# Order of ScalarE's work within a unit: the copies between turning and weighing ahead of the next unit's exponentials

## The edit

In the list of steps the exp of the next unit moves from right behind turn to behind the steps between, and so stands right ahead of pv. TensorE, VectorE, GpSimd and SyncE take no part in the step exp, so their instructions keep their order; ScalarE's are reordered.

```diff
@@ -141,9 +141,9 @@
             if begun:
                 order.append(("fill", units[n + 1]))
             order.append(("turn", u))
-            if begun:
-                order.append(("exp", units[n + 1]))
         order += between
+        if u and begun:
+            order.append(("exp", units[n + 1]))
         if u:
             order.append(("pv", u))
     return order
```

## The program it belongs to

```python
# first attention, 4 heads of 16
content_score = einsum('bshd,bthd->bhst', q + u_bias, k)
pos_score = rel_shift(einsum('bshd,thd->bhst', q + v_bias, p))
attn = softmax((content_score + pos_score) / sqrt(D), axis=-1)
h = h + einsum('bhst,bthd->bshd', attn, v).reshape(B, S, D) @ Wout + bout
# second, causal, 8 heads of 64
q = (x @ Wq).reshape(b, n, HEADS, DIM) * DIM ** (-0.5)
kv_scores, indices = _pk(x, Wq_pk, pk_keys)       # two top-16 of 64, then top-16 of their sums, softmax
k = einsum('bnhk,bnhkd->bnhd', kv_scores, keys_table[ind])
v = einsum('bnhk,bnhkd->bnhd', kv_scores, values_table[ind])
attn = softmax(where(causal, einsum('bihd,bjhd->bhij', q, k), neg), axis=-1)
h = h + einsum('bhij,bjhd->bhid', attn, v).transpose(0, 2, 1, 3).reshape(b, n, HEADS * DIM) @ Wo
```

## The kernel as it stood

| | before |
|---|---|
| time, median of 3 (lowest to highest) | 6694.37 us (6689.61 to 6697.68) |
| time of the profiled execution | 6688.44 us |
| its span | 6686.4 us |
| TensorE matmul busy | 5209.3 us (78%) |
| VectorE busy | 4559.3 us (68%) |
| GpSimd busy | 4412.8 us (66%) |
| ScalarE busy | 2781.5 us (42%) |
| mean granted TensorE clock | 0.861 |
| chain that ended last, by engine | PE 33%, POOL 24%, DVE 15%, issue 14%, ACT 7%, DVE queue 5% |

### One profiled run, no edit

How to read it: one execution, slowest core, us unless ns; L and a number is a source line. 1 busy time by engine, 2 the same in 40 slices (tenths; PEclk the granted TensorE clock), 3 DMA queues, 4 the chain that set the end, 5 groups by cost and what they waited for, 6 DMA issues and landing times.

```text
span 6686.4 us, 150729 instructions
## 1 busy us (share of the span) xinstructions
PE 5209.3 (78%) x47144; PEld 4055.7 (61%) x47144; DVE 4559.3 (68%) x16861; ACT 2781.5 (42%) x8051; POOL 4412.8 (66%) x4629
## 2 busy tenths in 40 slices
PE   5557777888887777888788777888888787788877
PEld 1235666666665666666666556666666666666656
DVE  1367777777766777777677677777776677777752
ACT  0023344444444434444444343444444444444434
POOL 0007777776666677777666677777766677777774
PEclk8667888988998878888899888888988877898988
DMA  5213323323232333332222323332322232332331
GB/s 105 51 25 86 99 80 92 94 79 89 78 89 72 86 89 86 93 89 81 80 84 73 87 79 92 93 85 85 95 74 73 83 93 79 92 93 82 88 91 49
DMA packets 298019, 554.00 MB, mean 83 GB/s; under 512 B 115573, under 2 KB 119669, under 8 KB 296693
## 3 DMA queue, kind: packets, MB, share of 16 engines
q0 software_dynamic: 149024, 308.58, 17.6%
q1 hardware_dynamic: 148214, 235.64, 11.6%
HBM read 535.73 MB, written 8.13 MB: 81 GB/s over the span
## 4 chain that ended last, share of the span: by engine, by line
PE 33%; POOL 24%; DVE 15%; issue 14%; ACT 7%; DVEq 5%; DMA 1%; SPq 0%; ACTq 0%; POOLq 0%
POOL union L508 24%; PE ps L761 6%; PE ps L656 5%; PE ps L628 4%; ACT union L856 4%; PE ps L611 3%; PE ps L780 2%; DVE rowpart L1094 2%; PE ps L640 2%; DVEq L1097 2%; PE ps L535 2%; PE ps L801 1%; PE ps L746 1%; PE ps L624 1%; DVE scratch_v L1169 1%
## 5 line engine op out<-in xcount | busy, mean ns | idle before, releaser
L508 POOL DMA_INDIRECT union<-in_kv,index x4608 | 4399.1, 955 | 1887.4 <-issue 1616.9
L864 ACT ACTIVATE union<-ps 128x512 f32<-128x512 f32 (+3 forms) x1344 | 676.7, 551 | 1460.3 <-PE ps L640 1453.4
L856 ACT ACTIVATE union<-ps,rowmax 128x512 f32<-128x512 f32 (+3 forms) x1344 | 850.2, 645 | 663.8 <-DVE rowmax L1098 455.3
L1094 DVE TENSOR_REDUCE rowpart<-ps 128x1 f32<-128x512 f32 (+3 forms) x1216 | 729.3, 643 | 232.5 <-PE ps L628 194.8
L656 PE MATMUL ps<-union,v 128*64 128x128 f32 (+1 forms) x9600 | 649.6, 320 | 244.8 <-ACT spread L894 187.6
L640 PEld LDWEIGHTS ps<-ident,union 128*128 128x128 f32 x4800 | 590.1, 147 | 284.7 <-issue 278.8
L746 PE MATMUL ps<-union 64*128 64x128 f32 x6144 | 504.1, 308 | 315.5 <-ACT union L864 129.0
L761 PE MATMUL ps<-spread,union 128*128 128x128 f32 x6144 | 720.8, 279 | 0.7 <-DMA union<-in_kvd 0.5
L761 PEld LDWEIGHTS ps<-spread,union 128*128 128x128 f32 x6144 | 709.2, 195 | 3.6 <-issue 2.1
L656 PEld LDWEIGHTS ps<-union,v 128*64 128x64 f32 (+1 forms) x9600 | 463.2, 134 | 370.5 <-ACT spread L894 216.7
L746 PEld LDWEIGHTS ps<-union 64*128 64x128 f32 x6144 | 434.1, 210 | 394.7 <-issue 394.6
(11 more groups left out here) (182 smaller groups left out, 7381.2 us busy)
## 6 DMA issues: line engine op xcount, KB each, us to landing
union<-in_kvd SPq DMA_DIRECT2D x768, 256.0 KB
union<-in_kv,index POOLq DMA_INDIRECT x4608
union<-in_x SPq DMA_DIRECT2D x4, 2048.0 KB, 13.2
union<-in_x SPq DMA_DIRECT2D x4, 1920.0 KB, 21.9
rot<-in_c_rot SPq DMA_DIRECT2D x48, 128.0 KB
xt<-xT_scratch SPq DMA_DIRECT2D x48, 32.2 KB
h_scratch<-kT POOLq DMA_DIRECT2D x4, 384.0 KB, 12.7
xT_scratch<-kT POOLq DMA_DIRECT2D x4, 384.0 KB, 3.5
```

The source lines that it names most:

```text
L508: pool.indirect_dma_start(rows[n % RING][:, s, :], None, a["kv"], bass.IndirectOffsetOnAxis(index[t % 2][:, at:at + 1], 0),).then_inc(gath ...
L856: act.activation(probs[i][:, g * BANK:g * BANK + w], S_ps[:, bank * BANK:bank * BANK + w], ACT.Exp, bias=rowmax[:, i:i + 1], accum_out=tot ...
L864: act.activation(probsT[:, g * BANK:g * BANK + w], bank[:, 0:w], ACT.Copy).then_inc(turned_kept, 1)
L1094: ins = dve.tensor_reduce(rowmax[:, i:i + 1] if len(blocks) == 1 else rowpart[:, i, n:n + 1], S_ps[:, c:c + columns_of(u, g)], AX.X, ALU.m ...
```

## A guess before measuring

Nearly saturated GpSimd gathers and a loop of TensorE, VectorE and ScalarE were taken to bound the kernel together. Half of 404 us, 200 us, less 100 us gave 100 us: from 6,694 to 6,590 us, between 6,460 and 6,710 us.

## Timing with the edit

Faster: a run takes 2.9% less time than it did.

| | before | after |
|---|---|---|
| time, median (lowest to highest) | 6691.99 us (6674.77 to 6697.68), 4 runs | 6496.61 us (6493.48 to 6501.67), 4 runs |
| ratio to before, 95% interval | | 0.9711 (0.9695 to 0.9728) |
| span of the profiled execution | 6686.4 us | 6499.7 us |
| TensorE matmul busy | 5209.3 us | 5079.1 us |
| VectorE, ScalarE busy | 4559.3, 2781.5 us | 4553.4, 2764.9 us |

The kernel became 195 us faster, 2.9%. No work was taken away: every engine executes as many instructions as before. The busy time of VectorE, ScalarE and GpSimd hardly moves; that of TensorE falls by 130 us with the same 47,144 matmuls. The spans lie 187 us apart, so TensorE's idle time fell by only 57 us.

The account below looks back on a forecast made before the run.

Parts of the forecast that it names:

- the main mechanism: In ScalarE's order: copies go out as soon as TensorE has made them, and weighing runs beside the exponentials.
- The gathers as a ceiling: At GpSimd: gathers with issue make about 5,780 us; without any of their 269 us the kernel still takes over 6,400 us.
- The removed wait, "404 us in 211 waits": TensorE ahead of weighing, waiting for the spread copy: 217 + 188 = 404 us, half counted as on the path.
- The debit of 100 us: At the next scores, in units with the long table product: waits for exponentials, 96 units at 1 us, about 100 us.
- The sum: Whole kernel: 200 us gained less 100 us lost, so 100 us; from 6,694 us to 6,590 us.
- The earlier hand-back of gathered rows: At the mix copy: gathered rows are freed one to three exponentials earlier, at 645 ns each.
- The rival, a wait at the next scores that replaces the removed one: At next scores: maxima slip 1 us in over a third of 576 units; about 6,780 us; slower 0.20.

## Looking back

### Why the prediction was right, and which of its steps were not

It forecast 6590 us, between 6460 and 6710 us, and faster at 0.72. Measured: 6496.61 us, inside the range. The direction, the main mechanism (copies that no longer stand behind exponentials) and the cap held. The sizes of its terms did not, and one credit that it named, the earlier hand-back of rows, was no cause. That the time came out inside the range is in part luck: two errors of its sum worked against each other, as told below.

**The main cause.** In the old order ScalarE's copies of the work between turning and weighing stood behind the next unit's exponentials, and those behind row maxima that VectorE had yet to deliver. TensorE ran out of rotating PSUM banks and stood. TensorE's waits for these copies, added over its matmul rows from the first scores on, were 620 us before and 134 us after (without the copies of the turning itself); its waits for exponentials rose from 115 to 361 us, those for gathered rows from 228 to 420 us. So its idle time fell by only 57 us; the other 130 us of the 187 us between the spans are matmuls that took less time at a higher granted clock. What the new order is worth when the gathers don't stand in the way is shown by the two kernels with half of them left out: 6549.4 us in the old order, 6112.76 us in the new one, 437 us less, of which 256 us are again shorter matmuls. No run held the clock fixed, so how far the removed waits alone would have gone is open. In the full kernel 195 us show, because GpSimd's gathers then set the pace.

**The gathers as a ceiling: right.** The prediction said that the gathers with their issue take about 5,780 us, and that the kernel would take over 6,400 us without any of the 269 us that GpSimd stood for rows to be handed back. After the change 70 us of those are left, and the rise of TensorE's wait for gathered rows from 228 to 420 us shows who waits for whom. The Trainium skill, "Perfetto Trace Analysis", section "What 'DMA-bound' means", names this kind of limit: the issuing engine's track is one row of DMA slices, and what they show is the making of descriptors. The trace agrees as far as it shows: 4,608 gathers of 955 ns on GpSimd, mostly 0.30 us apart, while the DMA engines were 31% busy between 700 and 6300 us. What a gather's slice holds is the page's word.

**The removed wait, "404 us in 211 waits": wrong.** The prediction added two rows, 217 us of the weight load and 188 us of the matmul, as if they were different waits. They are the same stalls seen on TensorE's two queues; one of them in the timeline of the kernel before reads

```profile
3623.79 1.29 PEld L656 LDWEIGHTS ps<-union,v 128*64 128x64 f32 x24 [1.87 <-ACT spread L894]
3623.80 1.53 PE L656 MATMUL ps<-union,v 128*64 128x128 f32 x24 [1.69 <-ACT spread L894]
```

So this wait was about 200 us. The step missed in the other direction as well: it looked only ahead of weighing, while TensorE also stood for these copies at the build (L746), the mix (L780) and the output projection (L801), and only 233 of the 620 us lay ahead of weighing.

**The debit of 100 us: mis-sized.** The prediction took off 1 us for each of the 96 units with the long table product, where TensorE would wait for the delayed exponentials at its next scores. With the exponentials put back into the shade of that product the kernel took 6489.18 us, 7 us less than the changed kernel, with overlapping intervals. TensorE does wait some 60 us more for exponentials through these units, but the kernel's end doesn't move with them: in this run its wait for gathered rows was 487 us instead of 420. Of the 246 us more that TensorE waits for exponentials the other 185 us stayed, so they belong to the other units, which the debit left out. What they would cost with the gathers out of the way was not tried.

**The sum: mis-sized for these two reasons.** Half of 404 less 100 gave 100 us; measured were 195 us. With the wait counted once, the same working is half of 188 less 100 and gives no gain at all, so the double count happened to stand in for the waits that were left out. Nor did the sum hold anything for the clock: the same matmuls took 130 us less of TensorE.

**The earlier hand-back of gathered rows: not a cause.** The prediction counted it on the credit side. With the hand-back alone put back behind the exponentials the kernel took 6504.83 us, 0.9714 (0.969 to 0.9738) of before, against 0.9711 for the change as it is. In the units that hold a hand-back the whole change, copies and all, was worth 51 us; the early hand-back by itself, in the old order of copies, was not tried. GpSimd's wait is shorter because TensorE comes to the mix sooner, not because ScalarE reports it sooner.

**The rival, a wait at the next scores that replaces the removed one: real and too small.** TensorE's wait for exponentials did rise, by 246 us, but the wait for copies fell by 486 us. The 6,780 us that the prediction gave it don't follow from its terms: 1 us in a third of the 576 units is 192 us, which makes 6,886 us, or 6,790 us if half of it counts.

**Why half of the change is worth less than half.** With the change only in the units that have a mix, the kernel took 6642.86 us, only in the others 6667.28 us: 51 and 27 us, together 78 of 195. Where a unit kept the old order, TensorE's waits roughly doubled in the first of these kernels (for the build behind the projection's copy from 86 to 163 us, at the output projection from 63 to 129 us). It got ahead in one unit and stood in the next.

### What to carry to other kernels

An engine that serves two others in order should do first what is ready: copies that TensorE waits for ahead of work that waits for a third engine's result, so long as the delayed work has slack. Look for it where the waiting engine's releaser is a short copy that stands right behind work with a wait of its own, and change all units of the loop at once: here half of them gave far less than half of the gain. Before a sum is made from waits, take only one of TensorE's two queues, and work out how far the next limit lies: here it let 195 of 437 us through.

### What the runs showed of the hardware

The clock was part of the gain, and no term of the prediction. In the kernel before, behind a stall of 2.49 us, the granted clock was 0.64 on average over 4.7 us, and 32 mix matmuls took 1.93 us; with the stall cut to 0.48 us it was 1.00 (2.4 GHz) there and the same 32 took 1.08 us. The changed kernel has its fall a little later, behind the 2.30 us of waiting for exponentials. Both falls come a little after the matmuls have started again; first the kernel before, then the changed one:

```profile
3604.30:3605.00 0.70, 0.65 (x10) 0.69 (x12) 0.00 (x0) 0.16 (x1) 0.00 (x0) 0.96 0.00 0
3605.00:3608.30 3.30, 3.30 (x58) 2.79 (x58) 0.00 (x0) 1.36 (x3) 0.00 (x0) 0.50 0.00 0
```

```profile
3487.50:3489.00 1.50, 1.36 (x9) 0.96 (x10) 0.00 (x0) 1.40 (x5) 0.95 (x1) 1.00 0.23 55
3489.00:3499.00 10.00, 7.33 (x18) 4.22 (x18) 7.72 (x38) 2.12 (x4) 7.84 (x8) 0.50 0.21 53
```

Over the whole kernel the mean granted clock rose from 0.861 to 0.879 and TensorE's busy time fell by 130 us; with half of the gathers left out, from 0.867 to 0.904 and by 256 us. Most of the 130 us, 102 us, lies in two groups of matmuls which stood right behind removed waits, the weighing (L656) and the output projection (L801). Their rows before, and below them after, with count, busy us and mean ns, and the idle us with its releasers:

```profile
L656 PE MATMUL ps<-union,v 128*64 128x128 f32 (+1 forms) x9600 | 649.6, 320 | 244.8 <-ACT spread L894 187.6 <-ACT vT L920 45.8 <-ACT union L864 8.5
L801 PE MATMUL ps<-wo,raw 128*128 128x64 f32 (+1 forms) x768 | 147.4, 372 | 64.6 <-ACT vT L920 62.9 <-ACT raw L869 1.7
```

```profile
L656 PE MATMUL ps<-union,v 128*64 128x128 f32 (+1 forms) x9600 | 594.7, 295 | 30.1 <-ACT spread L894 20.2 <-ACT union L864 8.4
L801 PE MATMUL ps<-wo,raw 128*128 128x64 f32 (+1 forms) x768 | 100.6, 287 | 1.7 <-ACT raw L869 1.7
```

The Trainium skill, "TensorE: Matmul & The Clock Gate", section "HAM oscillation — how this bites in real kernels", tells of matmuls that come in short bursts between waits and start each burst at the low clock. The trace agrees in part: the low clock comes behind the waits, but in the rows above each burst starts at or near 1.00, and the 0.50 comes 0.7 and 1.5 us later. So a removed stall of TensorE can be worth more than its own length, and one that only moves, as in the unit that took 19.32 us before and 19.50 us after, takes the low clock with it.
